# A recommendation tower on one core: group transposes moved ahead of z and into the pairs, a second layer between two halves of Gram products, a bias row set earlier, a transpose cut in three

### What does this kernel compute?

```python
# 512 samples, 26 tables of 128-wide fp32 rows (1000 to 125000 rows each), dense_x (512, 128)
e = stack([tbl_f[ids[:, f]] for f in range(26)], axis=1)        # (512, 26, 128)
combined = concatenate([e, dense_x[:, None, :]], axis=1)        # (512, 27, 128)
z = einsum('bfd,bgd->bfg', combined, combined)[:, triu_i, triu_j]   # 351 pairs per sample
h = concatenate([z, dense_x], axis=1)                           # (512, 479)
h = maximum(h @ W_top1 + b_top1, 0)                             # W_top1 (479, 512)
h = maximum(h @ W_top2 + b_top2, 0)                             # W_top2 (512, 256)
y = h @ W_top3                                                  # W_top3 (256, 1)
```

### Which lines change?

- Group 7 is turned behind lookup 8 rather than between lookup 9 and the second half of tile 0's Gram products; group 8 is turned ahead of lookup 10 rather than behind it.
- Tile 2: groups 9, 10 and 11 are turned ahead of `transpose_z(1)`, group 12 behind it and ahead of `pairs(1)`. Before, 9 and 10 stood ahead of z, 11 behind it, 12 behind the pairs.
- Tile 3: groups 13 and 14 stand ahead of `transpose_z(2)`, 15 behind it, and 16 and 17 inside the pairs of tile 2. Before, 13 stood ahead of z, 14 behind it, and 15, 16 and 17 behind the pairs, around `layer2(2)`.
- `layer2(2)` stands between the halves of tile 3's Gram products; `dense(3)` and the product that brings in the bias `b2` stand behind both halves.
- The last Gram result is turned in three parts (6, 9 and 11 of 26 features) rather than two (15 and 11), and ScalarE's first two packs need only the first part.
- ScalarE copies in the new order.

```diff
@@ -47,7 +47,7 @@
 GROUPS = [[4, 4, 4, 3, 2], [4, 4, 4, 3], [4, 4, 4, 3], [4, 4, 4, 2, 1]]
 GROUP_AT = [(_t, _g, sum(GROUPS[_t][:_g]), _m) for _t in range(TILES) for _g, _m in enumerate(GROUPS[_t])]
 FIRST = [sum(len(_g) for _g in GROUPS[:_t]) for _t in range(TILES + 1)]
-GROUPS_AFTER = {2: [0], 3: [1], 4: [2], 5: [3], 6: [4], 7: [5], 8: [6]}
+GROUPS_AFTER = {2: [0], 3: [1], 4: [2], 5: [3], 6: [4], 7: [5], 8: [6, 7]}
 
 
 def first_tile(k):
@@ -63,7 +63,7 @@
 ZK = GAT[-1] // ZC
 assert ZK * ZC == GAT[-1] and ZK <= P and sum(GSIZE) == FI
 AHALF = 5
-JHALF = GFROM[AHALF]
+JPART = [0, GFROM[2], GFROM[AHALF], FI]
 
 
 def pair_rows():
@@ -374,14 +374,16 @@
                     pe.wait_ge(w2_in, 16 * C1 // 2)
                 elif t < TILES - 1:
                     pe.wait_ge(y_ready, t)
-                else:
-                    pe.wait_ge(group_used, FIRST[TILES])
-                    nc.tensor.matmul(ps_h2[t], ident[:, :], b2w3[:, 0, :], start=True, stop=False)
                 for c in range(C1):
                     pe.wait_ge(h1_relu, C1 * t + c + 1)
                     last = nc.tensor.matmul(ps_h2[t], h1T[:, t % 2, c, :], w2[:, c, :],
                                             start=c == 0 and t < TILES - 1, stop=c == C1 - 1)
                 last.then_inc(h2_done, 1)
+
+            def bias_last():
+
+                pe.wait_ge(group_used, FIRST[TILES])
+                nc.tensor.matmul(ps_h2[TILES - 1], ident[:, :], b2w3[:, 0, :], start=True, stop=False)
 
             pe.wait_ge(ident_r_ready, 1)
             keep_busy(WARM // 2)
@@ -394,10 +396,9 @@
                     transpose_group(n)
             gram(0, 0)
             lookup(FULL)
-            transpose_group(FIRST[2] - 2)
             gram(0, 1)
+            transpose_group(FIRST[2] - 1)
             lookup(FULL + 1)
-            transpose_group(FIRST[2] - 1)
             transpose_z(0)
             dense(0)
             pairs(0)
@@ -405,28 +406,33 @@
             layer2(0)
             gram(1, 1)
             dense(1)
-            transpose_group(FIRST[2])
-            transpose_group(FIRST[2] + 1)
+            for n in range(FIRST[2], FIRST[3] - 1):
+                transpose_group(n)
             transpose_z(1)
-            transpose_group(FIRST[2] + 2)
+            transpose_group(FIRST[3] - 1)
             pairs(1)
-            transpose_group(FIRST[2] + 3)
             gram(2, 0)
             layer2(1)
             gram(2, 1)
             dense(2)
             transpose_group(FIRST[3])
+            transpose_group(FIRST[3] + 1)
             transpose_z(2)
-            transpose_group(FIRST[3] + 1)
-            pairs(2)
             transpose_group(FIRST[3] + 2)
-            layer2(2)
+            pe.wait_ge(zT_done, TILES - 1)
+            for c in range(ZC):
+                layer1_pairs(2, 0, c)
+            transpose_group(FIRST[3] + 3)
+            for c in range(ZC - 1):
+                layer1_pairs(2, 1, c)
+            transpose_group(FIRST[3] + 4)
+            layer1_pairs(2, 1, ZC - 1)
             t = TILES - 1
-            transpose_group(FIRST[3] + 3)
-            transpose_group(FIRST[3] + 4)
             gram(t, 0)
+            layer2(t - 1)
+            gram(t, 1)
             dense(t)
-            gram(t, 1)
+            bias_last()
             for c in range(ZC):
                 transpose_last_z(c)
                 if c == 1:
@@ -517,26 +523,24 @@
             split_hi(FULL + 1)
             write_onehot(FULL + 1)
             copy_table(FULL)
-            copy_group(FIRST[2] - 2)
+            copy_group(FIRST[2] - 1)
             copy_table(FULL + 1)
-            copy_group(FIRST[2] - 1)
             relu1(0, 0)
             relu1(0, 1)
-            for n in range(FIRST[2], FIRST[2] + 3):
+            for n in range(FIRST[2], FIRST[3]):
                 copy_group(n)
             relu1(1, 0)
             relu1(1, 1)
-            copy_group(FIRST[2] + 3)
-            copy_group(FIRST[3])
-            copy_group(FIRST[3] + 1)
+            for n in range(FIRST[3], FIRST[3] + 3):
+                copy_group(n)
             relu1(2, 0)
+            copy_group(FIRST[3] + 3)
+            copy_group(FIRST[3] + 4)
             relu1(2, 1)
-            for n in range(FIRST[3] + 2, FIRST[4]):
-                copy_group(n)
             t = TILES - 1
-            act.wait_ge(gramT_done, t + 1)
             act.wait_ge(ztp_done, t - 1)
             for g in range(AHALF):
+                act.wait_ge(gramT_done, t + (1 if g < 2 else 2))
                 nc.scalar.copy(packed(t, g), square(g)).then_inc(z_act, 1)
             act.wait_ge(ztp_last, 1)
             act.wait_ge(h1_done, 2 * (t - 1))
@@ -583,7 +587,7 @@
                                     ).then_inc(gramT_done, 1)
 
             def pack_pairs(t, groups=range(len(GSIZE))):
-                dve.wait_ge(gramT_done, min(t, TILES - 1) + (2 if t == TILES - 1 else 1))
+                dve.wait_ge(gramT_done, t + (3 if t == TILES - 1 else 1))
                 if t >= 2:
                     dve.wait_ge(ztp_done, t - 1)
                 for g in groups:
@@ -642,8 +646,8 @@
             pack_pairs(2)
             copy_zT(2)
             finish(2)
-            transpose_gram(TILES - 1, 0, JHALF)
-            transpose_gram(TILES - 1, JHALF, FI)
+            for low, high in zip(JPART, JPART[1:]):
+                transpose_gram(TILES - 1, low, high)
             pack_pairs(TILES - 1, range(AHALF, AHALF + 2))
             pack_pairs(TILES - 1, range(AHALF + 2, len(GSIZE)))
             copy_last_zT(1)
```

### Where does the old version spend its time?

How to read it: one execution, slowest core, us unless ns; L and a number is a source line. 1 busy time by engine, 2 the same in 40 slices (tenths; PEclk the granted TensorE clock), 3 DMA queues, 4 the chain that set the end, 5 groups by cost and what they waited for, 6 DMA issues and landing times.

```text
span 165.4 us, 3380 instructions
## 1 busy us (share of the span) xinstructions
PE 101.8 (62%) x1452; PEld 83.1 (50%) x1452; DVE 62.2 (38%) x96; ACT 57.3 (35%) x109; POOL 61.5 (37%) x69
## 2 busy tenths in 40 slices
PE   5999900029211000079999821399999988697594
PEld 5776600017110000058768510299998876686493
DVE  1999400074000000299999945002305205210401
ACT  3699000072000000299999636002230520350210
POOL 4777777777777770000027777300000000000000
PEclk9999985556755555559999995559999999999969
DMA  4899962214421120007556962100000000000000
GB/s 138 213 246 228 222 154 54 57 50 127 129 58 48 48 63 16 0 4 220 157 156 166 330 224 54 39 4 4 0 4 4 0 4 4 4 0 4 4 0 1
DMA packets 6717, 13.37 MB, mean 81 GB/s; under 512 B 2032, under 2 KB 3312, under 8 KB 6703
## 3 DMA queue, kind: packets, MB, share of 16 engines
q1 hardware_dynamic: 4718, 9.10, 20.0%
q0 software_dynamic: 1984, 4.07, 9.8%
HBM read 13.16 MB, written 0.00 MB: 80 GB/s over the span
## 4 chain that ended last, share of the span: by engine, by line
PE 35%; another core or an unknown queue 28%; DVE 18%; issue 16%; ACT 1%; DVEq 0%; POOL 0%; POOLq 0%
DVE onehot L564 9%; PE ps_h L357 8%; PE ps_gram L321 8%; DVE table_lo L553 6%; PE ps_h L298 5%; PE ps_gram L298 4%; PE ps_h L382 3%; PE ps_h L352 2%; PE ps_tp L308 2%; DVE gramT L581 1%; PE ps_tp L382 1%; PE ps_z L273 1%; PE ps_z L330 1%; DVE zT L597 1%
## 5 line engine op out<-in xcount | busy, mean ns | idle before, releaser
L263 POOL DMA_INDIRECT rows<-in_tbl,ids_sb x62 | 60.7, 978 | 43.0 <-PE ps_tp L308 23.3
L564 DVE TENSOR_TENSOR onehot<-ids_bc,ps_h 125x1536 fp32r<-125x1536 int16 (+1 forms) x20 | 33.4, 1668 | 46.9 <-remote 46.9
L298 PE MATMUL ps_gram<-onehot,table_hi 125*128 125x512 f32 x72 | 32.1, 465 | 30.0 <-ACT table_hi L448 15.5
L298 PEld LDWEIGHTS ps_gram<-onehot,table_hi 125*128 125x128 f32 x72 | 15.8, 222 | 38.3 <-issue 19.4
L298 PE MATMUL ps_gram<-onehot,table_lo 125*128 125x512 f32 x72 | 29.6, 426 | 3.4 <-issue 3.4
L448 ACT CAST table_hi<-table_raw 125x1024 fp32r<-125x1024 f32 x11 | 11.5, 1043 | 51.8 <-remote 48.6
L321 PE MATMUL ps_gram<-featT 128*26 128x26 f32 x1024 | 13.1, 196 | 13.1 <-issue 11.8
L321 PEld LDWEIGHTS ps_gram<-featT 128*26 128x26 f32 x1024 | 10.9, 110 | 16.1 <-issue 14.1
L298 PEld LDWEIGHTS ps_gram<-onehot,table_lo 125*128 125x128 f32 x72 | 14.8, 206 | 6.8 <-issue 3.4
L308 PE MATMUL ps_tp<-ident,rows 128*128 128x128 f32 x62 | 10.5, 279 | 10.8 <-issue 10.8
L553 DVE TENSOR_TENSOR table_lo<-table_raw,table_hi 125x512 fp32r<-125x512 f32 x22 | 15.1, 688 | 3.7 <-issue 3.7
(11 more groups left out here) (50 smaller groups left out, 69.2 us busy)
## 6 DMA issues: line engine op xcount, KB each, us to landing
table_raw<-in_tbl SPq DMA_DIRECT2D x11, 448.0 KB
w<-in_W SPq DMA_DIRECT2D x6, 256.0 KB
ids_bc<-in_ids_lookup SPq DMA_DIRECT2D x10, 128.0 KB, 3.6
rows<-in_tbl,ids_sb POOLq DMA_INDIRECT x62
table_raw<-in_tbl SPq DMA_DIRECT2D x11, 52.0 KB
denseT<-in_denseT SPq DMA_DIRECT2D x1, 256.0 KB, 3.9
b2w<-in_b2w SPq DMA_DIRECT2D x1, 256.0 KB
ids_sb<-in_ids SPq DMA_DIRECT2D x1, 52.0 KB, 1.8
```

The source lines that it names most:

```text
L263: nc.gpsimd.indirect_dma_start(out=rows[:, t % ROWB, n, :], out_offset=None, in_=tables[f], in_offset=bass.IndirectOffsetOnAxis(ap=ids_sb[ ...
L298: last = nc.tensor.matmul(table_bank[k][:, at:B], (table_hi, table_lo)[part][:, k % 2, c, :], onehot[:, k % 2, c, at:B], start=n == 0, sto ...
L564: nc.vector.tensor_tensor(onehot[:, k % 2, c:end, at:B], ids_of(k, 0).rearrange("k (o b) -> k o b", o=1).broadcast_to(part), row.rearrange ...
```

### How fast was the old version?

| | |
|---|---|
| three timed runs | 166.3, 166.9, 164.39 us, median 166.3 us |
| the profiled execution | 167.24 us; its span in the trace 165.4 us |
| busy over the span | PE 101.8 us (62%), DVE 62.2 (38%), ACT 57.3 (35%), GpSimd 61.5 (37%) |
| the chain that ended last | PE 35%, other or unknown queue 28%, DVE 18%, issue 16%, ACT 1% |
| first half of the Gram products of tile 0 | 97.06 to 108.26 us, most of it "issue" |
| 24 first-layer products with z (`pairs`), tiles 0, 1, 2 | 2.84, 2.94, 2.94 us |
| the same of tile 3 on the chain, 8 and then 16 | 1.94 and 2.53 us |
| end of those Gram products to the last store | 108.26 to 163.64 us |

### Faster or slower?

Change in run time: -4.0%.

The changed kernel takes 159.45 us (median of ten runs, 157.94 to 161.49) against 165.69 us (ten runs, 164.39 to 166.9): ratio 0.9598, 95% interval 0.9542 to 0.9654, faster by 6.2 us by the medians. That lies under the forecast range of 160.8 to 165.9 us. The profiled executions have spans of 165.4 and 159.0 us, 6.4 us apart. By the ratio, which leaves out the slower, disturbed runs of either kernel (both profiled executions, 167.24 and 160.85 us, are among them), the gain is 6.7 us.

What follows compares the result with a forecast made beforehand. From 108 us on TensorE's order was taken to set the end, with waits for z or group copies. Gains 0.6 + 0.2 - 0.7 + 2.1 + 0.4 = 2.6 us, plus 0.7 for the clock, gave 163.2 us, between 160.8 and 165.9.

Steps and rivals of the forecast that it cites:

- tile 2's groups moved ahead of its pairs: Tile 2: last group's 0.49 us and 0.77 us copy wait go, 0.5 us charged for later z; net about 0.6 us gained.
- groups 7 and 8: The two groups moved earlier on TensorE: perhaps 0.2 us more gained.
- tile 3's second group ahead of z, two more inside tile 2's pairs: Tile 3: a second group ahead of z and two small groups inside the pairs cost about 0.7 us together.
- tile 2's pairs to the last 24 products: groups, copy wait, dense product: Groups leave (0.7 us), copy wait shrinks by 0.3 us, dense product (1.1 us) fills the last z wait: about 2.1 us gained.
- bias product: At the chain's end: moved into TensorE's wait for the last z, 0.4 us gained.
- clock: Last products: filled wait may keep 2.4 GHz, another 1.5 us gained; given a half, so 0.7 us.
- The danger named: Filled waits shift TensorE's issue stalls (16% of the chain) or the clock falls earlier; eats over 2.6 us, time 167.5 us.
- The transpose in three parts: Last Gram result: the wait for the last z is then just full, so this gives next to nothing.

### Why was the prediction wrong: the direction held, the clock and the instruction stalls were mis-sized?

The main cause of the gain: TensorE's work of the last two tiles was put where it had stood idle, and that idle time was of three kinds: waits for copied groups, stalls marked "issue", and the wait for the last z. The largest part, 2.7 us, lies between the pairs of tile 2 and tile 3's Gram products: the second layer of tile 2 (1.73 us) went between the Gram halves, where it took the place of an instruction stall and of the dense product (the halves with what stands between them: 4.95 us before, 4.96 after), the waits for group copies went (0.62 us), and the groups take 0.34 us less there. The next, 1.6 us, is a clock that no longer falls. The rest comes in smaller parts. Measured: 165.69 to 159.45 us, and 5.70 us in the traces from tile 1's Gram products on. Term by term, gains in us:

| term of the forecast | forecast | in the traces |
|---|---|---|
| tile 2's groups moved ahead of its pairs | 0.6 | 0.49 |
| groups 7 and 8 | 0.2 | not seen |
| tile 3's second group ahead of z, two more inside tile 2's pairs | -0.7 | +0.30 |
| tile 2's pairs to the last 24 products: groups, copy wait, dense product | 2.1 | 3.13 |
| bias product | 0.4 | 0.15 |
| clock | 0.7 | 1.63 |
| sum | 3.3 | 5.70 |

The forecast's own arithmetic was off by little: 3.3 us from 166.3 us is 163.0 and not 163.2 us, and tile 2's 0.49 + 0.77 - 0.5 is 0.76, booked as 0.6.

**The clock, forecast at even odds and booked with 0.7 us, was 1.6 us in full.** Before, TensorE idled 1.49 us ahead of the last z, and then worked at a granted clock of 0.50 (the 1.2 GHz level) for over 2 us; the last 24 products took 1.94 and 2.53 us. After, with the dense and bias products in that wait, the clock stayed at 1.00 and they took 1.16 and 1.79 us. With seven useless products in the wait and nothing else changed, the kernel before went from 167.23 to 164.75 us and its products to the same 1.16 and 1.79 us. With the wait emptied in the changed kernel (the dense product put back between the Gram halves, the bias product at the head of the last second layer) they went back to 1.76 and 2.71 us. In all eight profiles of the study the clock fell behind this wait exactly where it was empty (two) and not where it was filled (six). The forecast had this mechanism and halved it, though the profile of before showed the empty wait and the fall behind it. The Trainium skill, in "TensorE: Matmul & The Clock Gate", Part 1, says that the clock has two levels, set by how busy TensorE has lately been; the granted clock of 1.00 and 0.50 agrees.

**The stalls marked "issue" were taken as fixed, and were not.** The sum left them where they were, and the forecast named them only as a danger. They fell from 2.94 to 1.48 us behind tile 1's first Gram half. The runs show how they behave: as if TensorE's instructions arrived in blocks of 256, that is 128 pairs of weight load and matmul. With 64 such pairs added early in the program every stall moved by 64 pairs, modulo 128. (Between one stall and the next the traces list 128, 252 or about 380 pairs; the 4 that are missing from the multiples are not explained by a run.) And a block does not begin until 2.9 to 3.8 us after the one ahead of it began, as 25 stalls in eight profiles have it; before, for instance, 76 of the 128 products of tile 3's first half are through at 149.86 us, and 128 pairs on the stall ends at 153.36, 3.50 us later. A Gram half's 128 pairs are through in 1.2 us, so two halves in a row run into it, and 1.9 us of products put between them lengthen the stretch by only 0.1 to 0.6 us. Eight kernels measure this, from the start of tile 3's first half to the end of the second:

| between the halves | stall, us | whole stretch, us |
|---|---|---|
| nothing (kernel before with dense and bias moved behind) | 1.99 | 4.56 |
| nothing (changed kernel with the second layer put ahead) | 1.88 | 4.39 |
| dense product, 1.09 us (kernel before) | 1.15 | 4.95 |
| dense product, 1.09 us (kernel before with seven useless products in the last wait) | 0.84 | 4.65 |
| second layer, 1.92 us (changed kernel) | 0.42 | 4.96 |
| second layer, 1.92 us (changed kernel with tile 3's groups put back) | 0.06 | 4.68 |
| second layer, 1.92 us (changed kernel with 64 pairs added early) | none | 4.34 |
| second layer and dense product, 2.81 us on the chain (changed kernel with the wait emptied) | none | 5.26 |

With the 64 pairs added, the block ended behind the halves, and its stall, 0.49 us, came between the first two transposes of the last z: where a stall falls depends on the number of instructions ahead of it.

**The term of 2.1 us around tile 3's Gram products was 3.1 us** (2.80 us less from the start of tile 2's pairs to the last 24 products, and 0.33 us of two groups that now stand inside the pairs and were charged apart). It had three groups going (0.7), a copy wait shortened by 0.3 and the dense product hidden (1.1). The dense product moved out from between the halves brought at most 0.4 us, since the stall took its place (table). What brought the gain was the second layer moved in: it left the stretch between the pairs of tile 2 and the Gram products, 2.69 us shorter with the groups and copy waits, while the halves with 1.92 us inside them stayed at 4.96 against 4.95 us. The forecast counted the second layer as the same work in another place. Put back ahead of both halves, with all else as changed, it made pairs of tile 2 to end of the second half 1.16 us longer (6.12 against 4.96 us), 1.9 us of stall taking part of its place. The two moves shortened this by 1.7 us in all (1.73 + 4.95 us before, 4.96 after), and the second layer alone brings 1.4 of it: with the dense product back between the halves beside it they took 5.26 us. The dense product moved behind them brings 0.1 to 0.4 us there, and its own time is hidden in the wait. The wait for copies went whole, 0.6 us. With tile 3's groups put back behind the pairs, pairs to Gram products took 4.84 instead of 3.28 us.

**The 0.7 us charged for a second group ahead of z and two small ones inside the pairs came, and a gain that the forecast had put at nothing outweighed it.** The two groups inside the pairs cost their 0.33 us. From the end of tile 2's dense product to its pairs it is 2.90 us with the change and 2.23 with tile 3's groups put back; without the stalls in them that is 2.08 and 1.74 us, so about 0.3 us for the second group. But from tile 2's first Gram product to the end of its dense product it went from 5.98 to 5.43 us, and the stall in tile 3's first group from 1.34 to 0.82 us, so that the whole stretch to the pairs became 0.63 us shorter. Other executions bear this out. The first of these took 5.93 to 6.19 us, with a stall of 0.23 to 0.50 us in tile 2's second half, in the three kernels with tile 2's last group behind the pairs, and 5.43 or 5.44 us without one in the four with the change's order there (the changed kernel, and those with the second layer, tile 3's groups or the empty wait put back). The stall in tile 3's first group was 0.81 to 1.34 us in those three and 0.49 to 0.82 us in those four. Why the order shortens these stalls is not shown.

**The bias product's 0.4 us was 0.15 us.** Before, its 0.43 us stood at the head of the last second layer, where the relu of the first layer was still under way; with it gone the second layer's own products take 2.01 instead of 1.74 us on the chain. It had been half hidden already.

**What was right.** Tile 2's groups gained 0.49 us (0.6 forecast). The danger named, stalls that grow or a clock that falls elsewhere, did not come: the granted clock of the changed kernel is 1.00 in every stretch from 118 us on. The transpose in three parts brought next to nothing, as forecast: from the last Gram product to the last 24 products it is 2.08 us with the change and 2.23 us in the kernel before with the dense and bias products moved and the transpose still in two parts. It was not tried by itself. The 0.2 us forecast for groups 7 and 8 are not seen: the lead of 0.69 us that the changed kernel's execution had ahead of them is 0.69 us behind them. From the end of tile 0's first Gram half to the start of tile 1's the eight profiles take 12.4 to 14.1 us, so that 0.2 us could not be seen there. The scatter goes at least in part with the granted clock, 0.81 over 108 to 118 us where the stretch took 14.1 us and 0.91 where it took 12.4.

**How certain.** The stretches are from one profiled execution of each kernel, and the timed runs of one kernel spread by 2%. The share of the clock is held by four kernels. But the two profiles in which it fell are of executions of 167.24 us (runs of that kernel: from 164.39 us) and of 163.22 us (from 159.78 us), and whether the clock falls in every execution with an empty wait stays open. That filling the wait saves time beyond the profiled execution is shown by the timed runs: 164.37 to 165.18 us in four against 166.3 to 169.1 us in seven. The share of the stalls is held by their positions and by the stretches above; that the blocks come by a fetch of instructions is an inference. Why the distance of blocks scatters, between 2.9 and 3.8 us, stays open.

### What carries over to other kernels?

Look for "issue" inside runs of small products and count instructions back to the last such stall: if the count is about a multiple of 128 pairs (256 instructions) each time, the stall is paid for already, and longer work (a layer with few, large products) put into the same block costs little (0.1 to 0.6 us for 1.9 us of products here), and work taken out gains little (0.1 to 0.4 us for 1.1 us). Fill a wait ahead of TensorE's last products with any work at hand, and price the clock from the stretch behind the wait in full when the profile shows that it fell there. Before a product is moved off the chain's end, see whether it hides a wait there.

### What did the runs show of the hardware?

- TensorE's instruction stream does not keep up with products of 9 ns each: its stalls fit blocks of 256 instructions that begin 2.9 to 3.8 us apart at the nearest. The profile's instruction queue moved 0.18 MB in 11 transfers, about 16 KB each. The Trainium skill, "Runtime: NRT & Kernel Launch", section "Instruction fetch mechanics", gives blocks of 16 KiB or 256 instructions, which agrees; it says that crossing a block is mostly hidden, and here it cost up to 1.99 us.
- A wait of 1.35 us with no stall ahead of it was followed by a granted clock of 0.50 for about 3 us, while 1.34 us of stall in tile 3's first group was followed by none. What sets the two apart is not shown.
- While the last gathers ran, the first Gram half of tile 0 took from 97.86 to 107.75 us with the change (97.06 to 108.26 us before), nearly all of it "issue". No run touched this; it is the largest idle stretch left in TensorE's part.
